# A matmul kernel of two layers: how the summed weight quarters of layer 0 are loaded, added and saved

## What was changed

- `raw` becomes one ring of four buffers in layer 0. It holds the weight units, the second operand of each weight sum, and the second operand of each difference of x; the two `xb` buffers go.
- A sum of two weight quarters is two plain loads and one VectorE addition in place, placed right behind `w_lo` of the unit before. Q4's and P6's start from the saved sum of an earlier phase, as before.
- The identity is added to the diagonal by a GpSimd instruction on the tile. The quarters with the identity alone (P1, Q3) are no longer saved; GpSimd adds it again in every pair.
- The finished sums, 16 of them in place of 20 saved tiles, are written out from ScalarE's queue, behind the cast to `w_hi`.
- The places of the other transfers in SyncE's queue follow when the ring's buffers come free, and the first loads of layer 1 stand in another order.

```diff
-    def n_adds(j, p, c, g):
-
-        if j > 0:
-            return 0
-        same = 1 if c == g else 0
-        return (same, 0, 1, 1 + same, same, 1, 1)[p]
-
-    def saved(j, p, c, g):
-
-        return j == 0 and p != P2 and (p not in (P1, Q3) or c == g)
+    def summed(j, p):
+
+
+        return j == 0 and p in (Q5, P6, P7, Q4)
+
+    def plus_i(j, p, q):
+
+        return ORDER[q] in ((0, 0), (1, 1)) and (p in (P1, Q3) or (j == 0 and p in (Q5, P6, P7)))
...
+    ring = [("w", 0)]
     for n in range(NU):
-        adds_of.append(adds_of[n - 2] if n > 1 else 0)
-        saves_of.append(saves_of[n - 2] if n > 1 else 0)
-        if n in at:
-            j, p, q = at[n]
-            adds_of[n] += n_adds(j, p, *ORDER[q])
-            saves_of[n] += saved(j, p, *ORDER[q])
+        if n + 1 < NU:
+            ring.append(("w", n + 1))
+            if n + 1 in at and summed(*at[n + 1][:2]):
+                ring.append(("+", n + 1))
+        ring.extend(("x", pp, g) for pp, g in fills_at.get(n, ()) if pp % 7 in (Q5, P6, Q3, P7))
+    place_of = {key: e for e, key in enumerate(ring)}
+    n_summed = list(itertools.accumulate(int(n in at and summed(*at[n][:2])) for n in range(NU)))
...
+    def saves_before(n):
+
+        return sum(1 for e in range(place_of["w", n] % 4, place_of["w", n] + 1, 4)
+                   if ring[e][0] == "w" and ring[e][1] in at and summed(*at[ring[e][1]][:2]))
+
+    def freed_at(e):
+
+        kind, n = ring[e][:2]
+        return n if kind == "w" else n - 1 if kind == "+" else fill_step(n, ring[e][2])
+
+    def step_after(d):
+
+        return next((n for n in range(NU) if place_of["w", n] >= 4 and freed_at(place_of["w", n] - 4) >= d), NU)
...
-            xb = [sb(f"xb{i}", [P, UE], F32, early) for i in range(2)]
+            raw += [sb(f"raw{i}", [P, UE], F32, early) for i in range(2, 4)]
...
-        w0_made = nc.dram_tensor("w0_made", (6, 4, P, UE), F32, kind="Internal").ap()
+        w0_made = nc.dram_tensor("w0_made", (4, 4, P, UE), F32, kind="Internal").ap()
...
+            def wait_free(e):
+
+                if e < 4:
+                    return
+                kind, n = ring[e - 4][:2]
+                if kind == "w":
+                    sp.wait_ge(w_lo_done, n + 1)
+                    if n in at and summed(*at[n][:2]):
+                        wait_saved(sp, n)
+                elif kind == "+":
+                    sp.wait_ge(w_summed, n_summed[n])
+                else:
+                    sp.wait_ge(x_formed, formed(n, ring[e - 4][2]))
+
+            def load_raw(e, src):
+                wait_free(e)
+                sp.dma_start(raw[e % 4][:, :], src).then_inc(raw_loaded[e % 4], 16)
...
             def load_w(n):
 
-                i = n % 2
                 if n in h_at:
                     b, g = h_at[n]
-                    src = x_units[b, g]
-                else:
-                    j, p, q = at[n]
-                    c, g = ORDER[q]
-                    u = 2 * c + g
-                    if j == 0:
-                        src = (quarter(0, 0, c, g), quarter(0, 1, c, g), a11(c, g), w0_made[2, u], quarter(1, 1, c, g),
-                               a22(c, g), w0_made[3, u])[p]
-                        if p == Q5 and c == g:
-                            sp.wait_ge(w_saved[unit(0, P1, q) % 2], 16 * saves_of[unit(0, P1, q)])
-                        if p == P6:
-                            sp.wait_ge(w_saved[unit(0, Q5, q) % 2], 16 * saves_of[unit(0, Q5, q)])
-                        if p == P7 and c == g:
-                            sp.wait_ge(w_saved[unit(0, Q3, q) % 2], 16 * saves_of[unit(0, Q3, q)])
-                        if p == Q4:
-                            sp.wait_ge(w_saved[unit(0, P6, q) % 2], 16 * saves_of[unit(0, P6, q)])
-                    else:
-                        src = (a11(c, g), quarter(0, 1, c, g), w0_made[2, u], w0_made[3, u], a22(c, g),
-                               w0_made[4, u], w0_made[5, u])[p]
-                        if j == 1 and saved(0, p, c, g):
-                            sp.wait_ge(w_saved[unit(0, p, q) % 2], 16 * saves_of[unit(0, p, q)])
-                if n >= 2:
-                    sp.wait_ge(w_lo_done, n - 1)
-                    if saves_of[n - 2]:
-                        sp.wait_ge(w_saved[i], 16 * saves_of[n - 2])
-                sp.dma_start(raw[i][:, :], src).then_inc(w_loaded[i], 16)
-
-            def save_w(n):
+                    load_raw(place_of["w", n], x_units[b, g])
+                    return
                 j, p, q = at[n]
                 c, g = ORDER[q]
-                i = n % 2
-                sp.wait_ge(w_added[i], 16 * adds_of[n])
-                sp.dma_start(w0_made[(0, None, 2, 3, 1, 4, 5)[p], 2 * c + g], raw[i][:, :]).then_inc(w_saved[i], 16)
+                v = 2 * c + g
+                a11, a12, a21, a22 = quarter(0, 0, c, g), quarter(0, 1, c, g), quarter(1, 0, c, g), quarter(1, 1, c, g)
+                if j > 0:
+                    if j == 1 and p in (Q5, P6, P7, Q4):
+                        wait_saved(sp, unit(0, p, q))
+                    load_raw(place_of["w", n], (a11, a12, w0_made[0, v], w0_made[1, v], a22, w0_made[2, v],
+                                                w0_made[3, v])[p])
+                    return
+                if p in (P6, Q4):
+                    wait_saved(sp, unit(0, Q5 if p == P6 else P6, q))
+                load_raw(place_of["w", n], (a11, a12, a11, w0_made[0, v], a22, a21, w0_made[1, v])[p])
+                if summed(j, p):
+                    load_raw(place_of["+", n], (None, None, a21, a22, None, a22, a12)[p])
+
+            def load_xb(pp, g):
+                s, t = 2 * (pp // 7), 2 * (pp // 7) + 1
+                load_raw(place_of["x", pp, g], (None, None, x_units[t, 2 + g], x_units[s, g], x_units[s, 2 + g],
+                                                x_units[t, g], None)[pp % 7])
...
-                if n - 2 in at and saved(at[n - 2][0], at[n - 2][1], *ORDER[at[n - 2][2]]):
-                    save_w(n - 2)
                 if n == 0:
                     load_x(0, 0)
                 load_w(n)
-                for pp, g in x_loads_at.get(n, ()):
-                    if (pp, g) != (0, 0):
-                        load_x(pp, g)
                 if n == 0:
+                    load_x(0, 1)
+                    sp.dma_start(eye[:, :], ident).then_inc(eye_loaded, 16)
                     sp.wait_ge(ids_loaded, 32)
-                    sp.dma_start(eye[:, :], ident).then_inc(eye_loaded, 16)
+                for pp, g in fills_at.get(n - 1, ()):
+                    if pp % 7 in (Q5, P6, Q3, P7):
+                        load_xb(pp, g)
+                for pp in range(1, 7 * NP):
+                    for g in range(2):
+                        if pp % 7 not in (P6, Q3) and n == step_after(fill_step(pp - 1, g)):
+                            load_x(pp, g)
                 for b in range(NB):
-                    if n == max(h_unit(b, 0) - 2, 0):
+                    if n == (step_after(h_unit(b - 1, 3)) if b > 0 else 0):
                         load_a(b)
                 for t in range(8 * NP):
-                    if n == (b_last(t - 1) + 2 if t > 0 else 0):
+                    if n == (step_after(b_last(t - 1) - 1) if t > 0 else 0):
                         load_b(t)
-                if n - 5 in at:
-                    j, p, q = at[n - 5]
-                    if p in (P2, Q3, P7, Q4) and q in (1, 3):
-                        keep_y(j, p, q // 2)
-                if n - PART_AFTER - 2 in at:
-                    j, p, q = at[n - PART_AFTER - 2]
-                    if p in (P2, Q3, P7, Q4) and q == 3:
-                        store_parts(j, p)
+                for j in range(NP):
+                    for p in (P2, Q3, P7, Q4):
+                        for c in range(2):
+                            if n == step_after(unit(j, p, 2 * c + 1) + 3):
+                                keep_y(j, p, c)
+                        if n == step_after(unit(j, p, 3) + PART_AFTER):
+                            store_parts(j, p)
...
+            load_t(0, 0, weight)
+            load_b(8 * NP - 1)
+            store_parts(NP - 1, Q3)
+            keep_y(NP - 1, P7, 0)
+            load_r(0, E_P1, 0, weight)
+            load_r(0, E_P1, 1, weight)
+            load_t(0, 1, weight)
+            keep_y(NP - 1, P7, 1)
             load_y(0, E_P1)
-            load_t(0, 0, weight)
             load_r(0, E_P1, 2, weight)
-            load_t(0, 1, weight)
-            load_r(0, E_P1, 0, weight)
             load_t(0, 2, weight)
-            keep_y(NP - 1, P7, 1)
-            load_r(0, E_P1, 1, weight)
             load_t(0, 3, weight)
...
-            def add_w(n):
-
-                j, p, q = at[n]
-                c, g = ORDER[q]
-                i = n % 2
-                pool.wait_ge(w_loaded[i], 16 * (n // 2 + 1))
-                if p not in (P1, Q3):
```

(118 more changed lines are left out.)

## The computation

```python
# x: 8 samples (512 x 2048), all float32
# layer 0: one shared weight, bias, and a rank-16 adapter by sample
y = x + (x @ base_weight.T + base_bias + (x @ A[id].T) @ Bw[id].T)
# layer 1: one of the weights by sample
out = y + y @ weight[id1].T
```

## Baseline

| | us |
|---|---|
| median of 3 runs | 2722.41 (2716.31 to 2725.22) |
| profiled execution | 2723.86 |
| span of the profile | 2722.2 |
| PE busy | 2609.5 (96%) |
| DVE busy | 1643.5 (60%) |
| ACT busy | 1044.9 (38%) |
| POOL busy | 124.7 (5%) |

### Profiler output for the unedited kernel

How to read it: one execution, slowest core, us unless ns; L and a number is a source line. 1 busy time by engine, 2 the same in 40 slices (tenths; PEclk the granted TensorE clock), 3 DMA queues, 4 the chain that set the end, 5 groups by cost and what they waited for, 6 DMA issues and landing times.

```text
span 2722.2 us, 26802 instructions
## 1 busy us (share of the span) xinstructions
PE 2609.5 (96%) x11136; PEld 2104.9 (77%) x11136; DVE 1643.5 (60%) x920; ACT 1044.9 (38%) x681; POOL 124.7 (5%) x114
## 2 busy tenths in 40 slices
PE   5978978999999999999999999999999999999999
PEld 4856756778877788777887888888888888888887
DVE  3443535465554655546557776776777676777674
ACT  3322212342223422334223545444544445444452
POOL 0000000000000000000000010101001010101000
PEclk9989989999999999999999999999999999999999
DMA  7688889564575655756558695967769496877954
GB/s 261 216 277 247 271 268 317 210 240 179 209 271 202 238 184 209 271 204 225 186 206 278 211 343 155 301 216 234 269 187 343 149 327 197 248 244 215 299 163 131
DMA packets 141756, 639.90 MB, mean 235 GB/s; under 512 B 14020, under 2 KB 34628, under 8 KB 84804
## 3 DMA queue, kind: packets, MB, share of 16 engines
q1 hardware_dynamic: 112336, 575.78, 57.8%
q0 software_dynamic: 29152, 62.40, 12.8%
q10 hardware_dynamic: 148, 0.01, 0.0%
HBM read 524.89 MB, written 113.25 MB: 234 GB/s over the span
## 4 chain that ended last, share of the span: by engine, by line
PE 84%; DMA 9%; DVE 3%; ACT 2%; issue 1%; SPq 0%; ACTq 0%; POOLq 0%; DVEq 0%
PE ps L1132 15%; PE ps L1134 15%; PE ps L1135 15%; PE ps L1065 12%; PE ps L1066 12%; PE ps L1067 12%; DMA raw<-in_base_units 3%; DMA w_made<-raw 2%; ACT w_hi L646 1%; DMA b_in<-in_lora_b_rows 1%; DMA raw<-in_ident 1%; PE ps L1075 1%; DMA raw<-w_made 1%; DVE w_lo L821 1%; DMA raw<-in_weight_units 1%
## 5 line engine op out<-in xcount | busy, mean ns | idle before, releaser
L1065 PE MATMUL ps<-x_hi,w_hi 128*128 128x512 f32 x1792 | 716.4, 400 | 102.0 <-DVE u L899 28.3
L1066 PE MATMUL ps<-x_lo,w_hi 128*128 128x512 f32 x1792 | 713.3, 398 | 0.0
L1067 PE MATMUL ps<-x_hi,w_lo 128*128 128x512 f32 x1792 | 712.6, 398 | 0.0
L1132 PE MATMUL ps<-w_hi,yc_hi 128*128 128x512 f32 x1792 | 705.9, 394 | 4.8 <-DVE yc_lo L968 4.8
L1134 PE MATMUL ps<-w_lo,yc_hi 128*128 128x512 f32 x1792 | 705.9, 394 | 0.0
L1135 PE MATMUL ps<-w_hi,yc_lo 128*128 128x512 f32 x1792 | 705.9, 394 | 0.0
L821 DVE TENSOR_TENSOR w_lo<-raw,w_hi 128x2048 fp32r<-128x2048 f32 x144 | 329.8, 2291 | 550.1 <-ACT w_hi L646 550.0
L646 ACT CAST w_hi<-raw 128x2048 fp32r<-128x2048 f32 x144 | 274.8, 1908 | 713.9 <-PE ps L1067 284.4
L1065 PEld LDWEIGHTS ps<-x_hi,w_hi 128*128 128x128 f32 x1792 | 341.9, 191 | 190.9 <-issue 71.6
L1067 PEld LDWEIGHTS ps<-x_hi,w_lo 128*128 128x128 f32 x1792 | 341.6, 191 | 80.5
L1066 PEld LDWEIGHTS ps<-x_lo,w_hi 128*128 128x128 f32 x1792 | 342.0, 191 | 79.1
(11 more groups left out here) (61 smaller groups left out, 1318.2 us busy)
## 6 DMA issues: line engine op xcount, KB each, us to landing
k_raw<-in_weight_units SPq DMA_DIRECT2D x76, 1024.0 KB, 7.0
raw<-w_made SPq DMA_DIRECT2D x72, 1024.0 KB, 4.9
y_in<-y_parts SPq DMA_DIRECT2D x112, 512.0 KB, 6.4
raw<-in_weight_units SPq DMA_DIRECT2D x52, 1024.0 KB, 6.8
xa<-in_x_units SPq DMA_DIRECT2D x40, 1024.0 KB, 6.2
raw<-in_base_units SPq DMA_DIRECT2D x40, 1024.0 KB, 5.1
raw<-in_x_units SPq DMA_DIRECT2D x32, 1024.0 KB, 5.1
xb<-in_x_units SPq DMA_DIRECT2D x32, 1024.0 KB, 6.8
```

Source lines behind the costliest of these rows:

```text
L1065: nc.tensor.matmul(bank, wh[:, r, o], xh[:, r, :], start=first, stop=False, skip_group_check=True)
L1066: nc.tensor.matmul(bank, wh[:, r, o], xl[:, r, :], start=False, stop=False, skip_group_check=True)
L1067: mm = nc.tensor.matmul(bank, wl[:, r, o], xh[:, r, :], start=False, stop=last, skip_group_check=True)
L1132: nc.tensor.matmul(bank, yh[:, k, s], kh[:, r, :], start=(starts and r == 0), stop=False, skip_group_check=True)
```

## Measured

The edit saved 1.7% of the run time.

| | before | after |
|---|---|---|
| median us | 2723.68 (2716.31 to 2725.22, 4 runs) | 2674.83 (2674.04 to 2675.71, 4 runs) |
| ratio | | 0.9826, 95% interval 0.9807 to 0.9845 |
| span of the profile | 2722.2 | 2672.4 |

What follows compares the result with a forecast made beforehand. TensorE bounds the kernel nearly everywhere, transfers the first pair of layer 0. 55 us back there, some 12 us before 140 us, nothing in layer 1, less 2 us: 65 us in all, 2657 us, range 2632 to 2695 us.

Steps and rivals of the forecast that it cites:

- the first pair of samples in layer 0: Layer 0, 20 to 460 us: transfers hold TensorE up, about 75 us lost after 140 us and 22 us before.
- 12 us were forecast: Before 140 us, in the first pair of layer 0: some 12 us expected back.
- serial loop of accumulating transfer, identity transfer and save: 140 to 460 us: two-buffer chain, 9.75 us accumulating transfer, identity, 9.52 us save, next load; removal returns 55 of 75 us.
- traffic would be the bound of what is left: 140 to 460 us: 83 MB need about 258 us at share 0.88, just above TensorE's 245 us.
- nothing happens in layer 1: Layer 1: no gain expected; after 460 us little is left to win.
- VectorE's in-order wait: Evictions held up by VectorE, with 16 more additions (37 us) and waits for the next unit's loads: 2 us lost.
- The forecast's strongest way to the other side: All pairs: in-order waits and buffer competition undo the gain, 5 us lost per later pair: 2735 us; chance of slower 0.06.

## Looking back

### Why the prediction was right, and where it was wrong

The time lay inside the forecast range of 2632 to 2695 us, and the direction was right. The gain was 49 us where 65 us were forecast, and the reason given for most of it was not the reason. The largest cause that one edit shows is the identity: added by a GpSimd instruction in place of an accumulating transfer, it took the kernel before from 2723.8 to 2704.7 us. The second is where the adapter rows stand in the queues, 11 to 15 us. The forecast had the first as one link of a loop, without a price of its own, and did not have the second. That the time came near is in good part luck: 49 us of other causes stood in for a sum of 65 us.

**That the first pair of samples in layer 0 is where the time is: right.** 137 matmuls more fit between 140 and 460 us, 32 us at 0.231 us each. Up to 140 us it is 48 more, 11.1 us, where 12 us were forecast; 33 of them (7.6 us) come with the identity's edit alone. After 460 us the forecast saw little, and 8 more (1.8 us) fit up to 700 us.

**That the serial loop of accumulating transfer, identity transfer and save costs the time, and that its removal gives 55 us: mis-sized, and the wrong link of the loop.** The prediction read the chain of waits rightly, but took its longest link for the cause. With the sums put back to accumulating transfers and the rest of the change kept, the kernel took 2669.4 us, 5 us less than the changed kernel's 2674.8 us. The plain load and VectorE's addition brought nothing. The save in SyncE's queue was a link too, and a small one: put back there alone, the kernel took 2680.7 us, 6 us more (3.5 us by the ratios). The four buffers' distance gave about as much: with it held to that of two buffers, the kernel with accumulating sums went from 2669.4 to 2675.1 us. The short link, adding the identity, was worth most, the 19 us above.

**That traffic would be the bound of what is left: not borne out.** The forecast counted 83 MB and held the DMA share at 0.88. The stretch from 140 to 460 us moved 96 MB, as more of the work fits into it, and the share fell to 0.80; TensorE still lost 44 us of it: it was idle for 29 of the 320 us, and the mean granted clock was 0.94. In a kernel that leaves out 15 MB of the saves' writes, and so has its buffers back sooner, 15 us came back (2659.7 us). What makes the other 29 us was not taken apart.

**That nothing happens in layer 1: a miss of 5 us.** Where layer 1 begins, 21 more matmuls fit between 1370 and 2000 us, and a wait of 4.8 us for the first split of `y` is gone. The loads there stand in a new order that four buffers allow; no run tried the order alone.

**That VectorE's in-order wait would cost 2 us: not measured as such.** VectorE's additions in place of the accumulating transfers cost 5 us in all. With the addition moved behind the evictions the kernel took 2685.2 us, 10 us more, so a later place on VectorE does not bring them back. Whether they are the additions' own time, 16 of some 2.3 us, or the two ring places that each sum takes, was not tried. The forecast's strongest way to the other side, 5 us lost in each later pair, did not come: 2852 matmuls fit between 700 and 1370 us, against 2853. (Its sum should read 2737 us and not 2735: three pairs at 5 us on 2722 us.)

**What the prediction did not see: the adapter rows.** This is the second cause of the gain, beside the identity. In the kernel before, the rows that Q4 adds for its samples were loaded two units behind the last use, the first block behind a wait for a save in SyncE's queue, and GpSimd issued their accumulating transfer behind weight sums that wait for loads of their own. VectorE splits the rows ahead of the bank evictions, so TensorE waited 19.3 us and 9.1 us for evictions and ran 5 us at the lower clock behind each, at 0.43 us a matmul in place of 0.23 us. The diff moved GpSimd's transfers two units earlier and some of the plain loads one, in a line each. With all plain loads one unit and the transfers two units earlier, a two-buffer kernel of 2698.9 us took 2685.0 us; with the rows back at their old places, the changed kernel took 2685.8 us, 11 us more (15 us by the ratios). Load and transfer were not moved apart.

The Trainium skill states the rule behind it, in "DMA: Bandwidth & Descriptors", section "Anatomy of one DMA — SWDGE (gpsimd) path": the DMA engines themselves do not wait on semaphores, and any wait is made by the issuing sequencer before it dispatches. The trace agrees as to the issuing sequencer: in the kernel before, the last thing ahead of the adapter rows in the chain of waits is a save that landed at 367.1 us; SyncE waited for it for the sake of a weight's buffer, which the rows do not need, and issued the rows' load at 368.5 us.

So the 49 us come, step by step in measured kernels, from these. The kernels were measured in groups, each beside the kernel before, which took between 2719.1 and 2724.5 us there; the last column takes the steps from the ratios to it:

| kernel | us | step | by the ratios |
|---|---|---|---|
| before | 2723.8 | | |
| identity by GpSimd's instruction | 2704.7 | -19 | -20 |
| and saves on ScalarE's queue | 2698.9 | -6 | -4 |
| and adapter rows early | 2685.0 | -14 | -11 |
| and ring of four held at two units' distance, no saves for identity alone, layer 1's first loads in the new order | 2675.1 | -10 | -12 |
| and the ring's full distance | 2669.4 | -6 | -7 |
| and sums on VectorE: the changed kernel | 2674.8 | +5 | +7 |

The intervals of the ratios of neighbours overlap at the steps of 4 to 7 us, so each of these is less sure than the others. At the rows' step they touch (0.9894 and 0.99); the rows put back in the changed kernel are clear of it.

The -10 of the fourth step is not taken apart by runs; 10 matmuls more at the start of layer 1 (553 against 543 from 1370 to 1500 us) account for 2 us of it, 27 more up to 140 us (477 against 450) for 6 us. Steps may weigh otherwise in another order: the late rows cost 11 to 15 us in the changed kernel, the early ones gave 11 to 14 us in the old scheme, which is close to the same.

### What to carry to other kernels

The longest transfer in a chain of waits need not be what holds the kernel: look at the instruction that TensorE waits for, and follow that one back, on its own engine too, where small work can stand ahead of it. Small transfers that share an in-order queue with large, waiting ones are worth their own look at where they stand; here transfers of 256 KB of adapter rows counted for more than 16 MB of accumulating sums. When a diff of many parts moves the time, the part that is named in its title can be worth nothing, and only kernels with one part changed show it.

### What was not expected of the hardware

The identity on the diagonal, 256 KB by an accumulating transfer, took 4.4 to 8.5 us in the chain of waits of the kernel before:

```profile
8.93 8.54 DMA raw<-in_ident
...
203.98 4.41 DMA raw<-in_ident
```

GpSimd's instruction for it took 1.56 us on average (22 of them), in the changed kernel:

```profile
L600 POOL TENSOR_TENSOR raw<-raw,eye 128x512 f32<-128x512 f32 x22 | 34.4, 1561 | 954.6 <-DMA raw<-in_base_units 740.3 <-DVE raw L857 203.6 <-DMA eye<-in_ident 10.6
```

In the kernel before, a megabyte through the queue of mostly accumulating transfers took 5.6 us of all 16 DMA engines, a plain one 2.7 us (12.8% of 2722.2 us for 62.4 MB, 57.8% for 575.8 MB). No cost in time of that double price shows here: the kernel with four buffers and accumulating sums ran at a DMA share of 0.91 from 140 to 460 us, against 0.80 with VectorE's sums, moved 303 GB/s against 301, and its median was 5 us lower.
